# New places for half B's attention steps, a finer split of the last down projection, and one LayerNorm sum moved to GpSimd, in a transformer layer on eight cores

### Which function is being tuned?

```
x = x + attn(layernorm(x))          # x: 8192 tokens x 2048
x = x + ffn(layernorm(x))

attn: q, k = split(x @ Wq.T) * 64**-0.5, split(x @ Wk.T)    # per token 32 rows of 64
      v = x @ Wv.T                                          # per token 16 heads x 128
      att = softmax(q k^T)                                  # per token 32 x 32: heads attend to heads
      diff = att[:, :16, :16] - lam * att[:, 16:, 16:]
      out = diff @ v;  out = out * rsqrt(mean(out*out) + eps) * (1 - LAM_INIT)
      return out @ Wo.T + bo

ffn:  h = silu(x @ w_gate) * (x @ w_up)                     # 8192 hidden columns
      h_sparse = of every 4 neighbours of h keep the 2 largest by magnitude
      return h_sparse @ w_down
```

### What does the change do?

1. Half B's steps 8 to 15 get places of their own: a base block each, and offsets of their own for every part (the table STEP_AT), where they had shared one set of offsets.
2. The first two pairs of the last down projection run all seven products early over the six chunks whose masks are done. The last two chunks are then added by the plain scheme (four output blocks, two products each), first those of half A and then those of half B.
3. In the second norm, the sum of x1 over the 16 chunks is added by GpSimd instead of VectorE. The sum of squares stays on VectorE.
4. keep_two is issued in two parts for the dense blocks: the comparisons after the u block, the rest at the head of the next block, ahead of its wait.
5. In the value blocks of half B, three of the four weight tiles are given back to the loads as soon as their four matmuls are issued, not at the block's end.

```
-BASE = ([AT["q", 1, 0] + 2 + 4 * u for u in range(8)] + [AT_O + o for o in (-1, 4, 9)]
-        + [AT_G + o for o in (-3, 5, 12, 19, 26)])
+BASE = ([AT["q", 1, 0] + 2 + 4 * u for u in range(8)] + [AT_O + o for o in (-2, 4, 10, 20, 27, 33, 41, 49)])
 # AT_G is AT_O + 24
-V4_AT[8] = AT_O
+V4_AT[8] = max(V4_AT[8], AT_O)
-PARTS = {0: {"shift": 0, "exp": 0, "weights": 1, "values": (4, 6), "meansq": (5, 7), "apply": (5, 7)},
-         1: {"shift": 0, "exp": 3, "weights": 4, "values": (6, 9), "meansq": (7, 10), "apply": (7, 11)}}
+PART_NAMES = ("shift", "exp", "weights", "values0", "values1", "meansq0", "meansq1", "apply0", "apply1")
+STEP_AT = [(0, 0, 1, 4, 6, 5, 7, 5, 7)] * 8 + [(0, 2, 3, 6, 9, 7, 11, 8, 12), (0, 2, 3, 6, 9, 7, 11, 8, 12), (0, 2, 3, 6, 7, 7, 11, 9, 13), (0, 2, 4, 8, 10, 9, 11, 10, 14), (0, 1, 3, 5, 9, 7, 11, 8, 12), (0, 2, 3, 6, 9, 8, 11, 8, 12), (0, 2, 3, 6, 10, 7, 11, 6, 11), (0, 3, 3, 6, 8, 7, 11, 8, 12)]
...
 # gpsimd
+                if kind == "o":
+                    total = acc2[:, 0:512]
+                    e.wait_ge(l2_x1, 16 * hf + i + 1)
+                    if i == 0:
+                        if hf == 1:
+                            e.wait_ge(l2_add, 18)
+                        e.tensor_copy(total, x1_chunk(hf, i)).then_inc(l2_sum, 1)
+                    else:
+                        e.wait_ge(l2_sum, 16 * hf + i)
+                        e.tensor_tensor(total, total, x1_chunk(hf, i), ALU.add).then_inc(l2_sum, 1)
...
 # tensor
+                        if c % 4 == 3 and c < NCH - 1 and w in VB_TILES and n == TILES[w][3]:
+                            ins.then_inc(v_qt, 1)
...
+            def early(n, bank, weights, acts, start, signal):
+                for c in range(6):
+                    ins = e.matmul(bank, weights[:, 128 * c:128 * (c + 1)], acts[:, HALF * c:HALF * (c + 1)],
+                                   start=(start and c == 0), stop=(c == 5), skip_group_check=True)
+                if signal:
+                    ins.then_inc(t_mm[n - LAST_TAIL], 1)
+
+            def late(n, bank, one, acts_one, two, acts_two):
+                for weights, acts in ((one, acts_one), (two, acts_two)):
+                    for c in range(6, 8):
+                        ins = e.matmul(bank, weights[:, 128 * c:128 * (c + 1)], acts[:, HALF * c:HALF * (c + 1)],
+                                       start=False, stop=True, skip_group_check=True)
+                ins.then_inc(t_mm[n - LAST_TAIL], 1)
+
+            def split_pairs():
+
+                for n in TAIL:
...
+                    early(n, al[s], w1[:, 0:1024], x_of["11"], True, True)
+                    e.wait_ge(p_sw, 4 * n + 1)
+                    e.wait_ge(*copies_read(n - 2))
+                    early(n, ep[s], p_sums(n, 1), x_of["T1"], True, True)
+                    e.wait_ge(p_cp, 4 * n + COPY_P1)
+                    e.wait_ge(p_sw, 4 * n + 2)
+                    early(n, be[s], p_sums(n, 2), x_of["T2"], False, True)
+                    early(n, al[s], w1[:, 1024:2048], x_of["21"], False, False)
+                    e.wait_ge(p_cp, 4 * n + COPY_U2)
+                    e.wait_ge(p_sw, 4 * n + 3)
+                    early(n, be[s], p_sums(n, 3), x_of["T3"], False, True)
+                    e.wait_ge(p_sw, 4 * n + 4)
+                    early(n, ga[s], p_sums(n, 4), x_of["22"], False, True)
+                    e.wait_ge(p_cp, 4 * n + COPY_U3)
+                    early(n, be[s], w2[:, 1024:2048], x_of["T4"], False, False)
+                for half, kept_by in ((0, 31), (1, 32)):
+                    e.wait_ge(msk, kept_by)
+                    b1, b2 = [half_of(hid_t[half], k) for k in range(2)]
+                    for n in TAIL:
+                        s = n % 2
+                        w1, w2 = p_weights(n, 0), p_weights(n, 1)
+                        if half == 1:
+                            e.wait_ge(p_cp, 4 * n + COPY_P5)
+                        late(n, (al, ga)[half][s], w1[:, 0:1024], b1, w1[:, 1024:2048], b2)
+                        late(n, (be, ep)[half][s], w2[:, 0:1024], b1, w2[:, 1024:2048], b2)
...
 # vector
-                    ln2_add(hf, i)
...
-                        keep_two(hf, i // 4)
+                        keep_two(hf, i // 4, (0,))
+                if n >= 1 and BLOCKS[n - 1][0] == "u" and BLOCKS[n - 1][2] % 4 == 3:
+                    keep_two(BLOCKS[n - 1][1], BLOCKS[n - 1][2] // 4, (1,))
...
             for n in range(NP):
+                if n == LAST_TAIL:
+                    for k in range(1, 5):
+                        weight_sum(n + 1, k)
+                    pair_rest(n - 1)
+                    keep_of(0, 3, 3)
+                    keep_of(1, 3, 3)
+                    hidden_sums(3, 3, 0)
+                    pair_first(n)
+                    weight_sum(n + 2, 1)
+                    pair_rest(n)
+                    for k in range(1, 4):
+                        hidden_sums(3, 3, k)
+                        weight_sum(n + 2, k + 1)
+                    pair_first(n + 1)
+                if n in TAIL:
+                    continue
```

More of the change, by code:

```diff
@@ L104 @@
 P1, P5, P6, P2, P7, P3, P4 = range(1, 8)
+T_P1, T_P5, T_P6, T_P7, T_P3, T_C11, T_C21, T_C12, T_C22 = range(1, 10)
+TAIL = (LAST_TAIL, LAST_TAIL + 1)
 COPY_P1, COPY_P5, COPY_U2, COPY_U3 = range(1, 5)
@@ L117, in parts_at @@
     for u in range(16):
[L118 to L121, removed]
+        for name, off in zip(PART_NAMES, STEP_AT[u]):
+            if name.rstrip("01") == part and n == BASE[u] + off:
+                out.append((u, 1 if name[-1] == "1" else 0))
     return out
@@ L145 @@
 TILES = weight_tiles()
+VB_TILES = [w for w, (k, i, first, last) in enumerate(TILES) if k == "v" and BLOCKS[first][1] == 1 and i % 4 < 3]
 W0 = len(TILES)
@@ L269, in build_program @@
     blk_mm = sem("block_matmuls")
+    v_qt = sem("v_b_tiles_read")
     l_dve, l_act = sem("lambda_dve"), sem("lambda_act")
@@ L283, in build_program @@
     l2_x1, l2_sq, l2_add, l2_mm = sem("ln2_x1"), sem("ln2_square"), sem("ln2_added"), sem("ln2_sums")
+    l2_sum = sem("ln2_x1_added")
     l2_m2, l2_var, l2_log, l2_rs = sem("ln2_mean2"), sem("ln2_var"), sem("ln2_log"), sem("ln2_rstd")
@@ L287, in build_program @@
     acc_out = [sem("acc_a_stored"), sem("acc_b_stored")]
+    t_mm = [sem("split_pair_products%d" % k) for k in range(2)]
     p_mm, p_cp, p_sw = sem("pair_products"), sem("pair_copies"), sem("pair_weight_sums")
@@ L305, in qk_count, with tile_read @@
         return sum(1 for m in range(n + 1) if BLOCKS[m][0] in "qk")
+    def tile_read(w):
+        if w in VB_TILES:
+            return v_qt, VB_TILES.index(w) + 1
+        return blk_mm, TILES[w][3] + 1
     def w_slot(w):
@@ L367, in p_acts, with done @@
                 "T2": t[0][:, :], "T3": t[1][:, :], "T4": t[2][:, :]}
+    def done(n, product, split):
+        if n in TAIL:
+            return t_mm[n - LAST_TAIL], split
+        return p_mm, 7 * (n if n < LAST_TAIL else n - 2) + product
     def alpha_read(n):
@@ L394, in tile_in @@
                 if w >= NSLOT:
-                    e.wait_ge(blk_mm, TILES[w - NSLOT][3] + 1)
+                    e.wait_ge(*tile_read(w - NSLOT))
                 dst = ws16[w % NSLOT] if kind in "gu" else w_slot(w)
@@ L445, in _ @@
                     else:
-                        e.wait_ge(p_mm, 7 * ((w - NSLOT - W0) // 2 + 1))
+                        e.wait_ge(*done((w - NSLOT - W0) // 2, P4, T_C22))
                     tile = 16 * q + (x + 8 * k if kind == "d" else 2 * x + k)
@@ L546, in ln2_sums @@
             def ln2_sums(hf):
-                e.wait_ge(l2_add, 34 * (hf + 1))
+                e.wait_ge(l2_add, 18 * (hf + 1))
                 e.wait_ge(a_exp, STEPS_BEFORE_LN2[hf])
@@ L669, in _, with product @@
                     logits(BASE.index(n))
-            def product(bank, weights, acts, start, chunks=range(8)):
-                for c in chunks:
+            def product(bank, weights, acts, start):
+                for c in range(8):
                     ins = e.matmul(bank, weights[:, 128 * c:128 * (c + 1)], acts[:, HALF * c:HALF * (c + 1)],
                                    start=(start and c == 0), stop=(c == 7), skip_group_check=True)
-                if 7 in chunks:
-                    ins.then_inc(p_mm, 1)
@@ L678, in last_down_early @@
[L678 to L682, removed]
+                ins.then_inc(p_mm, 1)
+            def early(n, bank, weights, acts, start, signal):
[4 more added lines that the diff above has]
+                    ins.then_inc(t_mm[n - LAST_TAIL], 1)
@@ new lines, in late @@
+            def late(n, bank, one, acts_one, two, acts_two):
[8 more added lines that the diff above has]
+                    w1, w2 = p_weights(n, 0), p_weights(n, 1)
+                    x_of = p_acts(n)
@@ L683, in last_down_early @@
                     for k in range(2):
                         e.wait_ge(w_in[p_slot(n, k)], 16 * ((W0 + 2 * n + k) // NSLOT + 1))
+                    e.wait_ge(*alpha_read(n - 2))
```

(88 more changed lines are left out.)

2 lines of the change are left out of this document (added).

### What does the profiler show before the change?

How to read it: one execution, slowest core, us unless ns; L and a number is a source line. 1 busy time by engine, 2 the same in 40 slices (tenths; PEclk the granted TensorE clock), 3 DMA queues, 4 the chain that set the end, 5 groups by cost and what they waited for, 6 DMA issues and landing times.

```text
span 1789.3 us, 26512 instructions; the slowest of 8 cores (1760.4 to 1789.3 us)
## 1 busy us (share of the span) xinstructions
PE 1714.6 (96%) x8775; PEld 776.6 (43%) x8872; DVE 1023.7 (57%) x1568; ACT 492.6 (28%) x714; POOL 204.0 (11%) x269
## 2 busy tenths in 40 slices
PE   6999999989988999999999999999999999999698
PEld 3444444434443344444444444444444444444243
DVE  4040466477554446334448778547777755887654
ACT  3126565333433111000022222212222212222111
POOL 1260343301100000000100000110000011000011
PEclk9999999999998788999999999999999999999899
DMA  9697767757745544544822224783223686223384
GB/s 302 202 228 235 227 209 216 222 142 227 223 137 176 178 126 148 166 153 123 251 97 95 73 93 134 237 247 112 89 76 118 182 248 183 95 80 109 96 244 155
DMA packets 96436, 297.69 MB, mean 166 GB/s; under 512 B 19888, under 2 KB 20144, under 8 KB 94384
## 3 DMA queue, kind: packets, MB, share of 16 engines
q1 hardware_dynamic: 79312, 236.20, 43.7%
q0 software_dynamic: 16992, 59.78, 10.3%
HBM read 247.71 MB, written 37.75 MB: 160 GB/s over the span
## 4 chain that ended last, share of the span: by engine, by line
PE 88%; DVE 7%; issue 2%; DMA 2%; ACT 1%; DVEq 0%; SPq 0%; another core or an unknown queue 0%; ACTq 0%
PE pd L621 32%; PE pd L673 17%; PE lg L673 14%; PE po L673 10%; PE pm L673 7%; PE pd L609 4%; DMA ws<-wg 1%; DMA x1A<-xt 1%; DMA ws<-wv 1%; DVE bd L970 1%; DVE tcb L932 1%; PE pd L637 0%; DVE asm L951 0%; PE po L582 0%; PE pd L541 0%
## 5 line engine op out<-in xcount | busy, mean ns | idle before, releaser
L621 PE MATMUL pd<-act,ws 128*128 128x512 bf16 (+1 forms) x2523 | 580.4, 390 | 5.0 <-issue 1.6
L621 PEld LDWEIGHTS pd<-act,ws 128*128 128x128 bf16 (+1 forms) x2560 | 253.6, 100 | 313.9 <-issue 61.2
L609 PE MATMUL pd<-ws,act 128*128 128x512 bf16 x437 | 98.5, 379 | 3.6 <-DMA ws<-wv 2.7
L621 PE MATMUL pd<-hid,ws 128*128 128x512 bf16 x406 | 99.8, 408 | 0.7
L517 POOL DMA_DIRECT2D acc<-stg x64 | 34.6, 541 | 570.6 <-DVE stg L1079 503.2
L673 PE MATMUL pd<-actt,ws 128*128 128x512 f16 x384 | 90.7, 379 | 0.0
L673 PE MATMUL pm<-act,ws 128*128 128x512 f16 x384 | 90.7, 379 | 0.0
L673 PE MATMUL pd<-act,sw 128*128 128x512 f16 x384 | 90.7, 379 | 0.0
L673 PE MATMUL po<-act,ws 128*128 128x512 f16 x384 | 90.7, 379 | 0.0
L673 PE MATMUL lg<-actt,ws 128*128 128x512 f16 x384 | 90.7, 379 | 0.0
L1158 DVE TENSOR_TENSOR hid<-gs,pd 128x512 bf16<-128x512 f32 x32 | 21.9, 686 | 116.6 <-PE pd L621 116.5
(11 more groups left out here) (186 smaller groups left out, 2435.5 us busy)
## 6 DMA issues: line engine op xcount, KB each, us to landing
ws<-wg SPq DMA_DIRECT2D x80, 512.0 KB, 4.3
ws<-wu SPq DMA_DIRECT2D x80, 512.0 KB, 4.3
ws<-wd SPq DMA_DIRECT2D x80, 512.0 KB, 5.3
ws<-wv SPq DMA_DIRECT2D x48, 512.0 KB, 5.8
stg<-acc SPq DMA_DIRECT2D x96, 256.0 KB, 6.7
ws<-wq SPq DMA_DIRECT2D x32, 512.0 KB, 5.2
ws<-wk SPq DMA_DIRECT2D x32, 512.0 KB, 4.6
ws<-wo SPq DMA_DIRECT2D x32, 512.0 KB, 4.7
```

Of the source, the lines that this page charges most:

```text
L609: ins = e.matmul(bank[:, :], act[hf][:, tok:tok + 128], w_slot(w)[:, 512 * (c % 4):512 * (c % 4 + 1)], start=(c == 0), stop=(c == NCH - 1))
L621: ins = e.matmul(bank[:, :], lhs[:, 128 * c:128 * (c + 1)], rhs, start=(c == 0), stop=(c == NCH - 1))
```

### How fast was the old version?

| | |
|---|---|
| time, median of 3 runs | 1792.94 us (1788.53 to 1947.59) |
| the profiled execution | 1790.79 us, span of the slowest core 1789.3 us |
| spans of cores 0 to 7 | 1783.6, 1788.9, 1760.4, 1762.1, 1767.0, 1763.7, 1789.3, 1784.5 us |
| their mean granted TensorE clock | 0.972, 0.971, 0.989, 0.988, 0.986, 0.986, 0.970, 0.973 |
| busy, core 6: TensorE (PE) | 1714.6 us, 96%, 8775 matmuls |
| VectorE (DVE), ScalarE (ACT), GpSimd (POOL) | 1023.7, 492.6 and 204.0 us |
| chain that ended last, by engine | PE 88%, DVE 7%, issue 2%, DMA 2%, ACT 1% |

### Faster or slower?

Run time went down by 3.8%.

The changed kernel took 1736.16 us (median of 4 runs, 1722.35 to 1750.08) beside 1791.31 us for the kernel before on the same occasion. The ratio is 0.9621, with a 95% interval of 0.9592 to 0.9651: faster. The other two took 1722.35 and 1722.88 us. The prediction was 1745 us, with a range of 1718 to 1768.

What follows compares the result with a forecast made beforehand. TensorE, busy 96% of the span, was taken as the bound. Gains of 18 + 5 + 16.5 + 3 = 42.5 us, less about 2 us of new waits, gave near 1750 us; leaning to 1745 us, range 1718 to 1768.

Steps and rivals of the forecast that it cites:

- The attention steps: Half B's attention: 18 of 22.6 us of TensorE waits saved, plus 5 us of lowered clock over 480 to 580 us.
- The early release of value tiles: Half B's value blocks: giving weight tiles back earlier, together with the split mask, gives 3 us.
- 2 us of new waits: Whole kernel: about 2 us of new waits taken off the 42.5 us sum of gains.
- The tail: Last down projection: 15 us of mask waits vanish, about 3 us of half clock return; net 16.5 us after costs.
- The sum on GpSimd: Second norm: moving 16 sums per half to GpSimd relieves VectorE off the path; gain 0.
- The lowered clock at 0.81: 580 to 740 us, slowest core at 0.82: fewer idle stretches remove it on all cores, time nearer 1722 us; a third.

### Why was the prediction right, and where it was not?

**The main cause.** The kernel is faster because TensorE, the engine that bounds it, no longer stands for VectorE, and no longer runs at half clock after it has stood. Where no core has a lowered stretch of clock the two kernels take 1768 and 1722 us: 46 us. With only the new places for half B's attention steps the kernel before took 1736 to 1740 us, a gain of 30 us; with only the new tail taken out of the changed kernel it took 1735.4 us, so the tail gives about 13 us. That leaves 3 us for the early release of value tiles and the mask in two parts. The parts do not simply add, though: with only the old places put back, the changed kernel took 1742 to 1747 us, 22 us more and not 30, since the mask in two parts shortens the longest wait at the old places from 8.1 to 3.7 us. One core without the stretch in both profiles (core 2) shows the books: its span went from 1760.4 to 1717.1 us, 43 us. Its waits for attention weights (15.4 us), for squares (7.0 us) and for the last masks (9.4 and 5.6 us) went to nought or 0.3 us, and those for the masks ahead of the down blocks from 7.7 to 3.3 us; new are 5.7 us for keys and 0.8 us for weights. That is about 35 us of waits. Its mean clock rose from 0.989 to 0.996, which makes up most of the rest.

**The attention steps: mechanism right, the remaining waits of another kind.** The prediction took 18 of 22.6 us of waits as saved, and 5 us of half clock behind them, 23 us in all, and expected four or five small waits for weights and squares to remain. None remained. With the new places alone 30 us came, 4 us of them from shorter waits for the masks ahead of the down blocks (7.7 to 3.4 us on cores without the stretch), which the prediction did not count; taken out of the changed kernel, the new places are worth 22 us. The clock over 480 to 580 us went from 0.93 to 1.00 on core 2 and from 0.90 to 1.00 on core 6, 7 to 10 us of slower clock, of which part fell on idle time. A single wait of 8.1 us, put back alone, cost about 10 us, some 2 us more than the wait.

**The early release of value tiles: a cost left out.** The prediction gave it 3 us together with the split mask and set 2 us of new waits against everything. In the changed kernel every core waits 3.6 to 5.7 us for the doubled keys of half B's first step; with the new places alone, where that step stands at the same place, no core does. With tiles given back sooner, the loads of output weights start 0.7 us before the keys' transfer, where they had started 1.9 us behind it, and the keys land late. This is by the order of the issues and by elimination, as the release was not run alone. What the release gives against this was not measured: with the new places alone TensorE waits 0.9 to 2.5 us for values and 1.0 to 4.9 us for value weights, most of which are gone in the changed kernel.

**The tail: mechanism right, size too large.** The prediction had 15 us of wait and 3 us of half clock gone, less 1.9 us: 16.5 us. The wait did vanish; 84 matmuls filled 18.1 us, as computed. On the fastest core the gain is 17 us. But the time is set by the slowest core, and there the term measured about 13 us. What the prediction left out: work that starts 15 us earlier needs its weights 15 us earlier, while the loads of 512 KB tiles, the accumulator parts coming in and the results going out already fill the DMA engines (share 0.91 of 1640 to 1700 us with the old tail, 0.95 with the new). In that stretch a weight tile landed 8.1 to 9.4 us after its issue with the old tail, and 18.2 to 24.2 us with the new (medians of the cores). Three of the eight cores waited for none, three 0.8 to 1.8 us, and two 3.4 us for a late tile, with about 3 us more for the lowered clock behind it.

**The sum on GpSimd: right.** It was priced at 0. With the sum back on VectorE the kernel took 1723.6 us, and the changed kernel beside it 1720.6 to 1724.2 us. VectorE has room there.

**The lowered clock at 0.81: the step that failed.** The prediction saw that the slowest core before ran 160 us at 0.82 while other cores did not, and gave a third to the case that fewer stops remove it. It then read the time before, 1791 us, as the kernel's own time and took everything off that. In the first comparison the stretch was indeed absent from the changed kernel's profile, and 68 us separate the profiled executions. But the kernel before takes another time by occasion: on one chip 1766 to 1772 us in six of seven runs, on another 1768 us three times and 1791 us once, the extra 22 us on two cores at a mean clock of 0.97. In the changed kernel cores of one die were likewise at 0.98 in two of the first four executions, at 1749 and 1750 us. So some 22 of the 68 us are not shown to be the change's. The predicted 1745 us and the measured 1736 us lie close for a reason that is partly luck: the prediction stood between having and not having the stretch, and so does the measured median. The sum of the terms alone, 40.5 us, is the better test; the clean measurement is 46 us, and by terms the tail came 3.5 us short and the new places, alone, 7 us over.

**What stays open.** What starts the stretch. One long wait does not suffice: with the 8.1 us wait put back, the mean clocks stayed at 0.993 to 0.996 in the profile. Nor do the old places with their waits of 10.6 and 3.9 us (0.992 to 0.995). Both were run where the kernel before did not have the stretch in most runs, so that the waits make it likelier is neither shown nor ruled out. They may not be needed at all: with the new places alone, which leave none of them, one run of 1768 us had two cores at 0.971 and 0.972, as the two long cores of the 1791 us; it was not traced. Nor is it shown whether the stretch is a short form of something longer: one run each of three kernels (2058 to 2083 us) had the four cores of one die at a mean clock of 0.816 to 0.832 over their whole span, and no trace of these runs was kept.

### What carries over to other kernels?

When a bounding engine stands for another one, look at what the other is doing at that moment: here VectorE was inside a 9 us mask, and it helped to ask for the weights mostly three or four blocks before their use, where it had been two, and to split the mask. When a gap is filled by work pulled forward, ask in the same breath whether the loads can be pulled forward too; and when loads are let go sooner, ask whose transfer they now land in front of. And before a time is used as the base of a sum, compare the cores: if some run the same work at another clock, take the base from those that do not.

### What was not expected of the hardware?

- A third level of TensorE's clock, 0.81, held on two of a die's four cores for about 160 us and then given back, with the same dense matmuls before, during and after (48, 39 and 48 in 10 us).
- GpSimd's add of two 128x512 f32 tiles takes 1.50 us on average and 1.26 us at the least, where VectorE's took 0.69 us: 1.8 to 2.2 times as long. The Trainium skill, "Trainium Architecture — The Big Picture", section "The five engines, in one table", says twice as slow for streaming elementwise work, and the trace agrees.
- VectorE's adds of squares that start inside a GpSimd add are held up until that has ended. The average of VectorE's 30 adds of squares went from 682 to 794 ns when GpSimd added beside them, but the median stayed at 681 ns: most took 0.68 us, and a few up to 1.57 us. On the slowest core GpSimd's add ran from 363.19 to 364.71 us, and VectorE's, begun at 364.17 us, took 1.10 us and ended 0.56 us behind it; those begun at 385.55 and 642.85 us ended 0.55 us behind theirs. With the sum back on VectorE none of the 30 took over 689 ns. It cost no time that shows, since VectorE was not what TensorE waited for. The adds of squares in the changed kernel (duration min/median/max, first and last start):

```profile
L967 DVE TENSOR_TENSOR acc<-acc,sq x30: 679/681/1567, 362.9 to 642.9; 128x512 f32<-128x512 f32 x30
```
